# Norming the first key head of a head-attention half on VectorE, behind the row maxima, and leaving ScalarE the second

## The chip, the cores and the metric

The kernel runs on all 8 cores of one Trainium2 chip, each core on two of the 16 sequences, with no exchange between cores. The metric is device microseconds of the slowest core. Five engines matter: TensorE (PE, with its weight loads as PEld), VectorE (DVE), ScalarE (ACT), GpSimd (POOL) and SyncE (SP), each of which works through its own program in order and meets the others at semaphores.

## The reference, cut to what matters

A post-norm decoder layer on x (16 x 128 x 256): a first attention with 32 small heads, then a head attention with 8 groups of heads, then a mixture of 32 experts, each followed by a layer norm. The change lies in the middle part:

```
ln_out = _ln(hidden_states, ln_w, ln_b)
q  = _ln(_fp8_linear_pertensor(ln_out, wq,  wq_scale,  q_in_scale ).reshape(b, s, g, hpg, d), qln_w,  qln_b)
k  = _ln(_fp8_linear_pertensor(ln_out, wk,  wk_scale,  k_in_scale ).reshape(b, s, g, d),      kln_w,  kln_b)
v  =     _fp8_linear_pertensor(ln_out, wv,  wv_scale,  v_in_scale ).reshape(b, s, g, d)
core = _gqa(q, k, v)                     # softmax(q k^T / sqrt(d)) v, 2 query heads to a key head, d = 128
qx = _ln(_fp8_linear_pertensor(ln_out, wqx, wqx_scale, qx_in_scale)..., qxln_w, qxln_b)
kx, vx = jnp.split(cond @ w_kv_x.T, 2)   # kx is normed too
xout = _gqa(qx, kx, vx)
out = _div_clamp_fp8(concat(core, xout), proj_smooth) @ wproj.T * (proj_in_scale * proj_w_scale)
```

Each query head and each key head is normed over its own 128 columns: minus the mean, times the reciprocal of the standard deviation.

## The kernel before, in words

The program has three stages on each core: the first attention, the head attention (function `stage_b`), and the experts (`stage_c`). The head attention is cut into 16 *halves*, numbered 0 to 15. A half is one pair of head groups (4 of them) of one sequence (2 of them), either over the sequence itself (even numbers) or over the context (odd numbers). It has four query heads and two key heads of 128 columns; a row of the 128 partitions is a token.

What one half goes through, with the helper that does it:

- TensorE multiplies the four query heads into one PSUM bank (`project_q`) and the two key heads with their values into another, `bank_kv` (`project_kv`, columns 0 to 255 keys, 256 to 511 values). There are two banks of each kind, used in turn.
- VectorE takes the moments of the six heads (`query_stats`, `key_moments`), GpSimd makes 1/std and -mean/std of them (`roots`).
- ScalarE norms the four query heads (`norm_q`) and the two key heads (`norm_k`) out of PSUM, one instruction a head, and copies the values (`keep_v`).
- TensorE turns them (`turn_q`, `turn_k`), ScalarE copies the turned heads with weight and bias (`keep_q`, `keep_k`), and TensorE makes the scores (`scores`).
- VectorE takes the negative row maxima (`maxima`), ScalarE the exponentials with their sums (`exps`), VectorE the reciprocals of the sums (`sums`), GpSimd the probabilities (`weights`); TensorE turns these (`turn_p`), ScalarE copies them (`keep_p`), TensorE weighs the values (`weigh`).
- VectorE scales the result (`scaled`) and, once in two halves, rounds it to fp8 by a chain of instructions (`rounding_begins`, `rounding_adds`, `rounding_ends`); TensorE multiplies it by the output weights (`out_product`) and VectorE adds that to x (`add_out`).

The order on each engine is written by hand in the helpers named `steady`. One turn H of the loop (2 to 13) mixes four halves: on ScalarE the norms, the values and the kept heads of half H + 1 with the exponentials of half H; on VectorE the maxima and sums of half H with the moments of half H + 3 and the scaling of half H - 1. After the loop a written-out tail finishes halves 14 and 15. Before the loop the two first halves are written out, too.

On ScalarE, in each turn, `norm_k(H + 1)` and `keep_v(H + 1)` stand between `keep_p(H - 1)` and `exps(H)`. On VectorE `maxima(H)` opens the turn. `k_normed` is the semaphore that tells TensorE that both key heads of a half are normed; `max_ready` tells ScalarE that the maxima are there.

Of the kernel before, what the change touches and what calls it, by code (L numbers as in the profile page):

```python
# [12 lines left out]
ALU = mybir.AluOpType  # L13
# [25 lines left out]
def ap_bcast(ap, axis, n):  # L39

    a = ap.unsqueeze(axis)
    shape = list(a.shape)
    shape[axis] = n
    return a.to_broadcast(shape)
# [698 lines left out]
XG, XH, XD = 8, 2, 128  # L743
PAIRS = XG // 2
PH = 2 * XH
# [153 lines left out]
def stage_b(nc, a, sem, sb, banks, xres, ident, e, a_done):  # L899
# [3 lines left out]
    HALVES = 2 * UNITS  # L903
    HEADS = PH + 2
    bank_q, bank_kv = (banks[0], banks[1]), (banks[2], banks[3])
# [5 lines left out]
    st, mv = sb("b_st", [P, 2, HEADS, 6], F32), sb("b_mv", [P, 2, HEADS, 2], F32)  # L911
    nvar, nrstd, nmean, nbias = (sb("b_" + n, [P, 2, HEADS], F32) for n in ("nvar", "nrstd", "nmean", "nbias"))
    normed = sb("normed", [P, 2, HEADS, XD], F32)
# [8 lines left out]
    wc_high = sem("wc_high")  # L922
    f_ready, st_done, var_ready = sem("f_ready"), sem("st_done"), sem("var_ready")
    rstd_ready, b_pool = sem("rstd_ready"), sem("b_pool")
    q_normed, k_normed, v_kept = sem("q_normed"), sem("k_normed"), sem("v_kept")
    turned, q_kept, k_kept = sem("b_turned"), sem("q_kept"), sem("k_kept")
    s_ready, max_ready, exp_done, recip_ready = sem("bs_ready"), sem("max_ready"), sem("exp_done"), sem("recip_ready")
    p_ready, pT_ready, pT_kept = sem("bp_ready"), sem("bpT_ready"), sem("bpT_kept")
# [1 line left out]
    cat_ready, y_ready, y_used = sem("cat_ready"), sem("by_ready"), sem("by_used")  # L930
    b_dve = sem("b_dve")

    pair = lambda h: h // (2 * NB)
    batch = lambda h: h // 2 % NB

# [74 lines left out]
    def split_high(act, gp, c):  # L1010
        act.wait_ge(e.wc_loaded[gp % 2], 16 * (gp // 2 + 1))
        if gp == 1:
            act.wait_ge(a_done, NB)
        if gp >= 2:
            act.wait_ge(f_ready, 2 * 2 * NB * (gp - 1))
        act.activation(wc_h[gp % 2][:, c], e.wc_raw[gp % 2][:, c], ACT.Copy).then_inc(wc_high, 1)

    def scalar(act):
        def norm_q(h):
            s = h % 2  # L1020
            act.wait_ge(rstd_ready, 1 if h == 0 else h + 2)
            for i in range(PH):
                ins = act.activation(normed[:, s, i, :], bank_q[s][:, i * XD:(i + 1) * XD], ACT.Identity,  # L1023
                                     bias=nbias[:, s, i:i + 1], scale=nrstd[:, s, i:i + 1])
            ins.then_inc(q_normed, 1)

        def norm_k(h):
            s = h % 2
            act.wait_ge(rstd_ready, h + 2)
            for i in range(2):  # L1030
                ins = act.activation(normed[:, s, PH + i, :], bank_kv[s][:, i * XD:(i + 1) * XD], ACT.Identity,  # L1031
                                     bias=nbias[:, s, PH + i:PH + i + 1], scale=nrstd[:, s, PH + i:PH + i + 1])
            ins.then_inc(k_normed, 1)

        def keep_v(h):
            act.activation(vv[h % 3][:].rearrange("p g d -> p (g d)"), bank_kv[h % 2][:, 2 * XD:4 * XD], ACT.Copy).then_inc(v_kept, 1)

        def keep_q(h):
            s = h % 2
            act.wait_ge(turned, 2 * h + 1)  # L1040
            act.activation(qT[:].rearrange("p h t -> p (h t)"), T_QP[:], ACT.Identity,  # L1041
                           bias=e.norm_b[:, s:s + 1], scale=e.norm_w[:, s:s + 1]).then_inc(q_kept, 1)

        def keep_k(h):
            s = h % 2
            act.wait_ge(turned, 2 * h + 2)
            act.activation(kT[:].rearrange("p h t -> p (h t)"), T_KO[:, 0:2 * P], ACT.Identity,  # L1047
                           bias=e.norm_b[:, 3 - s:4 - s], scale=e.norm_w[:, 3 - s:4 - s]).then_inc(k_kept, 1)

        def exps(h, heads=range(PH)):  # L1050
            s = h % 2
            act.wait_ge(max_ready, h + 1)
            for i in heads:
                ins = act.activation(probs[:, s, i, :], bank_s[s][:, i * P:(i + 1) * P], ACT.Exp,  # L1054
                                     bias=negmax[:, s, i:i + 1], accum_out=psum_[:, s, i:i + 1])
            if heads[-1] == PH - 1:
                ins.then_inc(exp_done, 1)

        def keep_p(h):
            act.wait_ge(pT_ready, h + 1)  # L1060
            act.activation(pT[:, h % 2].rearrange("p h t -> p (h t)"), T_QP[:], ACT.Copy).then_inc(pT_kept, 1)  # L1061

        def steady(at_end):
            split_high(act, *highs_at[1])
            for H in range(2, HALVES - 2):
                norm_q(H + 1)
                keep_p(H - 1)
                norm_k(H + 1)
                keep_v(H + 1)
                exps(H)  # L1070
                keep_q(H + 1)
                keep_k(H + 1)
                if H in highs_at:
                    split_high(act, *highs_at[H])

            norm_q(HALVES - 1)
            keep_p(HALVES - 3)
            norm_k(HALVES - 1)
            keep_v(HALVES - 1)
            exps(HALVES - 2, range(XH))  # L1080
            keep_q(HALVES - 1)
            keep_k(HALVES - 1)
            exps(HALVES - 2, range(XH, PH))
            exps(HALVES - 1)
            keep_p(HALVES - 2)
            keep_p(HALVES - 1)
            at_end(act)

        h = Stage()
        h.norm_q, h.norm_k, h.keep_v, h.keep_q, h.keep_k, h.keep_p, h.exps = norm_q, norm_k, keep_v, keep_q, keep_k, keep_p, exps  # L1090
        h.steady = steady
        return h
# [30 lines left out]
    def vector(dve):  # L1123
        link = Chain(dve, b_dve).link

        def maxima(h):
            s = h % 2
            dve.wait_ge(s_ready, h + 1)
            dve.tensor_reduce(negmax[:, s], bank_s[s][:].rearrange("p (h k) -> p h k", h=PH), AX_X, ALU.max,  # L1129
                              negate=True).then_inc(max_ready, 1)  # L1130

        def sums(h):
            dve.wait_ge(exp_done, h + 1)
            dve.reciprocal(precip[:, h % 2], psum_[:, h % 2]).then_inc(recip_ready, 1)  # L1134

        def scaled(h):
            s, gp = h % 2, pair(h)
            dve.wait_ge(o_ready, h + 1)
            dve.tensor_tensor(yb[h // 2 % 2][:, s], bank_s[s][:].rearrange("p (h t) -> p h t", h=PH),
                              ap_bcast(e.smooth_r[:, s, gp * PH:(gp + 1) * PH], 2, P), ALU.mult).then_inc(o_used, 1)  # L1140
# [9 lines left out]
        def rounding_adds(U, s=None):  # L1150
            link(dve.tensor_tensor(flat(total, s), flat(yb[U % 2], s), flat(magic, s), ALU.add))
# [4 lines left out]
        def add_out(U):  # L1156
            dve.wait_ge(y_ready, U + 1)
            x = xres[:, U % NB, :]
            dve.scalar_tensor_tensor(out=x, in0=T_KO[:, 0:D], scalar=e.out_scale[:, 0:1],
                                     in1=x, op0=ALU.mult, op1=ALU.add).then_inc(y_used, 1)  # L1160

        def steady(at_end):
            for H in range(2, HALVES - 2):
                rounds, adds = (H - 3) // 2, (H - 5) // 2
                maxima(H)
                if H % 2 == 1 and adds >= 0:
                    add_out(adds)
                scaled(H - 1)
                if H % 2 == 0 and rounds >= 0:
                    rounding_adds(rounds)  # L1170
                sums(H)
                if H % 2 == 1 and rounds >= 0:
                    rounding_begins(rounds)
                if H + 3 < HALVES:
                    query_stats(dve, H + 3)
                if H % 2 == 0 and rounds >= 0:
                    rounding_ends(rounds)
                if H + 3 < HALVES:
                    key_moments(dve, H + 3)

            maxima(HALVES - 2)
            scaled(HALVES - 3)
            rounding_adds(UNITS - 3)
            rounding_ends(UNITS - 3)
            maxima(HALVES - 1)
            sums(HALVES - 2)
            rounding_begins(UNITS - 2)
            sums(HALVES - 1)
            add_out(UNITS - 3)
            rounding_adds(UNITS - 2)  # L1190
            rounding_ends(UNITS - 2)
            scaled(HALVES - 2)
            rounding_begins(UNITS - 1, 0)
            add_out(UNITS - 2)
            at_end(dve, 0)
            rounding_adds(UNITS - 1, 0)
            rounding_ends(UNITS - 1, 0)
            scaled(HALVES - 1)
            rounding_begins(UNITS - 1, 1)
            at_end(dve, 1)  # L1200
            rounding_adds(UNITS - 1, 1)
            rounding_ends(UNITS - 1, 1)
            at_end(dve, 2)
            add_out(UNITS - 1)
# [7 lines left out]
        h = Stage()  # L1212
# [136 lines left out]
    s = Stage()  # L1349
# [503 lines left out]
```

## Time and profile before

| | us |
|---|---|
| median of 3 runs | 262.77 (262.49 to 263.22) |
| the profiled execution, its own time | 263.07 |
| its span on the slowest core (core 1) | 261.2 |
| spans of the other cores | 259.3 to 260.8 |
| busy in the span: PE, DVE, ACT, POOL | 237.2, 184.7, 177.5, 165.2 |

The span is the time from the first to the last instruction on a core; the time of an execution is a little longer than the longest span. The granted clock is the share of TensorE's full clock that the chip let through; its mean was 0.986 to 0.997 over the eight cores. Head attention takes the part of the span from about 57 to 158 us, the loop of `steady` the part from about 70 to 140 us. All rows below are of core 1.

### The profile page before, as it was taken

The page shows a single profiled execution, that of the slowest core. Times are in us where ns is not written, and L with a number is a line of the kernel's source. Part 1 is how long each engine was busy: PE and PEld are TensorE (multiplying, and loading weights), DVE is VectorE, ACT ScalarE, POOL GpSimd, SP SyncE. Part 2 cuts the span into 40 slices and gives each one's busy share as a digit, 9 for nine tenths or more (in the row PEclk, how much of TensorE's full clock was granted, in tenths as well). Part 3 has the DMA queues.
Part 4 walks back from the last instruction along what each step waited for, and adds up shares of the span by engine and source line. Part 5 has one row for each costly group of instructions (what it writes and reads, how often), then busy time and mean ns, then how long its engine had stood idle before and what let it go on. Part 6 is the DMA issues. An engine that isn't in the chain of part 4 may idle for free.

```text
span 261.2 us, 5152 instructions; the slowest of 8 cores (259.3 to 261.2 us)
## 1 busy us (share of the span) xinstructions
PE 237.2 (91%) x1680; PEld 206.9 (79%) x1680; DVE 184.7 (71%) x554; ACT 177.5 (68%) x480; POOL 165.2 (63%) x207
## 2 busy tenths in 40 slices
PE   2879999999899999999996798999999989999991
PEld 0446559799678888798974588999999989999991
DVE  0589558976658898989887784787777765555554
ACT  1149755498999999999999335566775666666620
POOL 4089113675587868855572416969887768888802
PEclk9999999999999999999999899999999999999996
DMA  4744910869715254240013001656676457540001
GB/s 112 179 127 136 205 67 3 247 161 244 241 29 214 74 179 156 87 82 4 0 13 68 3 0 60 178 169 191 191 182 184 130 150 197 177 136 4 0 3 40
DMA packets 11324, 30.16 MB, mean 115 GB/s; under 512 B 2593, under 2 KB 4514, under 8 KB 10658
## 3 DMA queue, kind: packets, MB, share of 16 engines
q1 hardware_dynamic: 9280, 19.53, 26.3%
q0 software_dynamic: 1440, 10.03, 14.2%
q10 hardware_dynamic: 578, 0.27, 0.5%
q8 instruction: 14, 0.23, 0.4%
q14 instruction: 12, 0.10, 0.2%
HBM read 31.66 MB, written 0.26 MB: 122 GB/s over the span
## 4 chain that ended last, share of the span: by engine, by line
PE 46%; ACT 24%; DVE 13%; POOL 7%; issue 4%; POOLq 0%; DVEq 0%; ACTq 0%
ACT sb_b_probs L1054 7%; PE bank L1704 6%; PE bank L1706 6%; PE bank L1705 6%; ACT sb_normed L1023 5%; PE bank L1299 4%; PE bank L1728 3%; PE bank L1730 3%; PE bank L1729 3%; ACT sb_normed L1031 3%; ACT sb_qTb L1041 2%; POOL sb_e_wl L1441 2%; ACT sb_b_pT L1061 2%; ACT sb_kTb L1047 2%; DVE sb_b_st L1102 2%
## 5 line engine op out<-in xcount | busy, mean ns | idle before, releaser
L1441 POOL TENSOR_TENSOR sb_e_wl<-sb_e_raw,sb_e_wh 128x768 fp32r<-128x768 f32 x40 | 74.2, 1863 | 18.2 <-ACT sb_e_wh L1461 15.1
L1704 PE MATMUL bank<-sb_x_h,sb_e_wh 128*128 128x256 f32 x160 | 45.0, 281 | 0.3 <-POOL sb_e_wl L1441 0.3
L1706 PE MATMUL bank<-sb_x_l,sb_e_wh 128*128 128x256 f32 x160 | 44.6, 279 | 0.0
L1705 PE MATMUL bank<-sb_x_h,sb_e_wl 128*128 128x256 f32 x160 | 44.6, 279 | 0.0
L1501 ACT ACTIVATE sb_e_hid_h<-bank 128x256 fp32r<-128x256 f32 x40 | 15.5, 386 | 31.1 <-DVE bank L1630 23.3
L1461 ACT ACTIVATE sb_e_wh<-sb_e_raw 128x768 fp32r<-128x768 f32 x40 | 33.4, 845 | 0.0
L1704 PEld LDWEIGHTS bank<-sb_x_h,sb_e_wh 128*128 128x128 f32 x160 | 30.1, 188 | 0.5 <-issue 0.5
L1705 PEld LDWEIGHTS bank<-sb_x_h,sb_e_wl 128*128 128x128 f32 x160 | 30.0, 188 | 0.0
L1706 PEld LDWEIGHTS bank<-sb_x_l,sb_e_wh 128*128 128x128 f32 x160 | 30.0, 188 | 0.0
L979 POOL TENSOR_TENSOR sb_b_probs<-sb_b_probs,sb_b_precip 128x256 f32<-128x256 f32 x32 | 21.4, 687 | 12.3 <-DVE sb_b_precip L1134 11.6
L1023 ACT ACTIVATE sb_normed<-bank,sb_b_nbias,sb_b_nrstd 128x128 f32<-128x128 f32 x64 | 25.4, 541 | 1.7 <-POOL sb_b_nbias L972 1.7
L1054 ACT ACTIVATE sb_b_probs<-bank,sb_b_negmax 128x128 f32<-128x128 f32 x64 | 23.5, 417 | 4.0 <-DVE sb_b_negmax L1129 4.0
L1564 DVE TENSOR_TENSOR sb_e_hid_l<-bank,sb_e_hid_h 128x256 fp32r<-128x256 f32 x40 | 17.0, 424 | 11.5 <-ACT sb_e_hid_h L1501 11.3
L1728 PE MATMUL bank<-sb_e_wh,sb_e_hid_h 128*128 128x256 f32 x80 | 23.0, 287 | 0.8 <-DVE sb_e_hid_l L1564 0.8
L971 POOL TENSOR_TENSOR sb_b_nrstd<-sb_b_nvar,sb_b_minus_half 128x6 f32<-128x6 f32 (+2 forms) x17 | 22.2, 1308 | 1.4
L1230 PE MATMUL bank<-sb_w,sb_xq_h 128*128 128x512 f32 (+1 forms) x64 | 22.1, 362 | 0.8 <-issue 0.8
L1730 PE MATMUL bank<-sb_e_wh,sb_e_hid_l 128*128 128x256 f32 x80 | 22.7, 283 | 0.0
L1729 PE MATMUL bank<-sb_e_wl,sb_e_hid_h 128*128 128x256 f32 x80 | 22.6, 282 | 0.0
L1231 PE MATMUL bank<-sb_w,sb_xq_l 128*128 128x512 f32 (+1 forms) x64 | 20.3, 338 | 0.0
L1292 PE MATMUL bank<-sb_b_pT,sb_vv 128*128 128x256 f32 x64 | 18.3, 411 | 1.9 <-ACT sb_b_pT L1061 1.9
L1276 PE MATMUL bank<-sb_kTb,sb_qTb 128*128 128x128 f32 x128 | 17.0, 276 | 1.1 <-ACT sb_kTb L1047 1.1
L1488 ACT ACTIVATE sb_e_sg<-bank 128x256 f32<-128x256 f32 x40 | 15.3, 383 | 3.9 <-PE bank L1706 3.9
(205 smaller groups left out, 641.2 us busy)
## 6 DMA issues: line engine op xcount, KB each, us to landing
sb_e_raw<-w_tiles SPq DMA_DIRECT2D x40, 384.0 KB, 3.6
sb_w<-w_pairs POOLq DMA_DIRECT2D x4, 1536.0 KB, 9.3
sb_wc_raw<-wc_pairs SPq DMA_DIRECT2D x4, 512.0 KB, 6.5
sb_wp<-wproj_pairs POOLq DMA_DIRECT2D x4, 512.0 KB, 9.0
sb_sel<-sel POOLq DMA_DIRECT2D x1, 1536.0 KB, 8.0
sb_xT<-xT SPq DMA_DIRECT2D x1, 256.0 KB, 4.1
sb_w_o<-w_oT SPq DMA_DIRECT2D x1, 256.0 KB, 3.3
sb_xres<-x SPq DMA_DIRECT2D x1, 256.0 KB, 7.2
```

The source lines that it names most:

```text
L971: link(pool.tensor_tensor(nrstd[:, s, part], nvar[:, s, part], e.minus_half[:, part], ALU.pow))
L1023: ins = act.activation(normed[:, s, i, :], bank_q[s][:, i * XD:(i + 1) * XD], ACT.Identity, bias=nbias[:, s, i:i + 1], scale=nrstd[:, s, i ...
L1054: ins = act.activation(probs[:, s, i, :], bank_s[s][:, i * P:(i + 1) * P], ACT.Exp, bias=negmax[:, s, i:i + 1], accum_out=psum_[:, s, i:i ...
L1230: pe.matmul(out, e.x_h[:, b, kind, c, :], w8[gp % 2][:, c, cols], start=(c == 0), stop=False)
L1441: pool.tensor_tensor(w_l[k][:], e.raw[t % RAWS][:], w_h[k][:].bitcast(F32), ALU.subtract).then_inc(w_ready, 1)
L1461: act.activation(w_h[k][:], e.raw[t % RAWS][:], ACT.Copy).then_inc(w_high, 1)
L1704: pe.matmul(bank[:, 0:NT], w_h[k][:, col], e.x_h[:, c, :], start=(c == 0), stop=False)
L1705: pe.matmul(bank[:, 0:NT], w_l[k][:, col], e.x_h[:, c, :], start=False, stop=False)
L1706: mm = pe.matmul(bank[:, 0:NT], w_h[k][:, col], e.x_l[:, c, :], start=False, stop=(c == KC - 1))
L1728: pe.matmul(out, hid_h[p][:, own(b)], wd_h, start=(t <= NCH), stop=False)
L1729: pe.matmul(out, hid_h[p][:, own(b)], wd_l, start=False, stop=False)
L1730: mm = pe.matmul(out, hid_l[p][:, own(b)], wd_h, start=False, stop=(chunk(t) or t == TILES - 1))
```

## The change

A new helper on VectorE, `norm_first_k`, norms the first key head of a half out of PSUM in one instruction: minus the mean, times 1/std. It is called for halves 3 to 15, each time right behind the maxima of the half before. `norm_k` on ScalarE norms only the second key head of these halves, and it first waits for a new semaphore, `first_k_normed`, that VectorE's instruction raises. Halves 0 to 2 stay as they were.

```diff
+    SHARED_FROM = 3
...
         def norm_k(h):
             s = h % 2
             act.wait_ge(rstd_ready, h + 2)
-            for i in range(2):
+            if h >= SHARED_FROM:
+                act.wait_ge(first_k_normed, h + 1 - SHARED_FROM)
+            for i in range(0 if h < SHARED_FROM else 1, 2):
                 ins = act.activation(normed[:, s, PH + i, :], bank_kv[s][:, i * XD:(i + 1) * XD], ACT.Identity,
                                      bias=nbias[:, s, PH + i:PH + i + 1], scale=nrstd[:, s, PH + i:PH + i + 1])
             ins.then_inc(k_normed, 1)
...
+        def norm_first_k(h):
+
+            s = h % 2
+            dve.wait_ge(rstd_ready, h + 2)
+            dve.tensor_scalar(normed[:, s, PH, :], bank_kv[s][:, 0:XD], mv[:, s, PH, 0:1], nrstd[:, s, PH:PH + 1],
+                              ALU.subtract, ALU.mult).then_inc(first_k_normed, 1)
+
...
             for H in range(2, HALVES - 2):
                 rounds, adds = (H - 3) // 2, (H - 5) // 2
                 maxima(H)
+                norm_first_k(H + 1)
...
             maxima(HALVES - 2)
+            norm_first_k(HALVES - 1)
             scaled(HALVES - 3)
```

On ScalarE one turn of the loop stood so before, in program order, with the semaphores that a row waits for (`sb_normed` from L1023 is `norm_q`, from L1031 `norm_k`; `sb_vv` is `keep_v`, `sb_b_probs` the exponentials):

```order
L1061 ACTIVATE sb_b_pT<-bank 128x512 [waits bpT_ready]
L1031 ACTIVATE sb_normed<-bank,sb_b_nbias,sb_b_nrstd 128x128 [waits rstd_ready]
L1031 ACTIVATE sb_normed<-bank,sb_b_nbias,sb_b_nrstd 128x128
L1036 ACTIVATE sb_vv<-bank 128x256
L1054 ACTIVATE sb_b_probs,sb_b_psum<-bank,sb_b_negmax 128x128 [waits max_ready]
```

It stands so now (the change's lines are numbered a little higher; L1034 is `norm_k`):

```order
L1064 ACTIVATE sb_b_pT<-bank 128x512 [waits bpT_ready]
L1034 ACTIVATE sb_normed<-bank,sb_b_nbias,sb_b_nrstd 128x128 [waits first_k_normed,rstd_ready]
L1039 ACTIVATE sb_vv<-bank 128x256
L1057 ACTIVATE sb_b_probs,sb_b_psum<-bank,sb_b_negmax 128x128 [waits max_ready]
```

One of the two norms is gone; the other has a second wait, and the copy of the values and the exponentials stand behind it.

On VectorE a turn with an even number opened so before (`sb_b_negmax` are the maxima, `sb_b_y` from L1139 is `scaled`, `sb_b_total` is `rounding_adds`, `sb_b_precip` is `sums`):

```order
L1129 TENSOR_REDUCE sb_b_negmax<-bank 128x4 [waits bs_ready]
L1139 TENSOR_TENSOR sb_b_y<-bank,sb_smooth_r 128x512 [waits bo_ready]
L1151 TENSOR_TENSOR sb_b_total<-sb_b_y,sb_b_magic 128x1024
L1134 RECIPROCAL sb_b_precip<-sb_b_psum 128x4 [waits exp_done,b_dve]
```

It opens so now:

```order
L1132 TENSOR_REDUCE sb_b_negmax<-bank 128x4 [waits bs_ready]
L1139 TENSOR_SCALAR sb_normed<-bank,sb_b_mv,sb_b_nrstd 128x128 [waits rstd_ready]
L1149 TENSOR_TENSOR sb_b_y<-bank,sb_smooth_r 128x512 [waits bo_ready]
L1161 TENSOR_TENSOR sb_b_total<-sb_b_y,sb_b_magic 128x1024
L1144 RECIPROCAL sb_b_precip<-sb_b_psum 128x4 [waits exp_done,b_dve]
```

The new norm (L1139 of the changed kernel) is the second instruction of the turn, between the maxima and the scaling. TensorE, GpSimd and SyncE keep their orders.

## Rows read from the trace of the kernel before

**Rows 1.** The page: busy time, share of the span, instructions of each engine.

```profile
PE 237.2 (91%) x1680; PEld 206.9 (79%) x1680; DVE 184.7 (71%) x554; ACT 177.5 (68%) x480; POOL 165.2 (63%) x207
```

**Rows 2.** Stretches: length, each engine's busy time, PEclk; two turns, two stretches nearer the end.

```profile
118.31:123.48 5.17, 5.10 (x32) 4.04 (x31) 4.68 (x19) 4.66 (x17) 3.23 (x6) 1.00 0.02 3
123.48:129.73 6.25, 6.25 (x45) 5.65 (x44) 5.52 (x21) 6.25 (x22) 3.49 (x6) 1.00 0.00 1
130.00:142.00 12.00, 10.46 (x69) 8.50 (x67) 9.31 (x26) 11.57 (x40) 7.20 (x13) 1.00 0.25 44
142.00:150.00 8.00, 5.09 (x27) 3.61 (x26) 6.50 (x12) 4.08 (x17) 3.09 (x4) 0.87 0.01 2
```

**Rows 3.** ACT in order of time, turns 10 and 11: start, duration, instruction [idle before <-releaser].

```profile
117.27 0.94 ACT L1031 ACTIVATE sb_normed<-bank,sb_b_nbias,sb_b_nrstd 128x128 f32<-128x128 f32 x2
117.96 0.53 ACT L1036 ACTIVATE sb_vv<-bank 128x256 f32<-128x256 f32 x1
119.00 0.37 ACT L1054 ACTIVATE sb_b_probs<-bank,sb_b_negmax 128x128 f32<-128x128 f32 x1 [0.51 <-DVE sb_b_negmax L1129]
...
123.36 0.87 ACT L1031 ACTIVATE sb_normed<-bank,sb_b_nbias,sb_b_nrstd 128x128 f32<-128x128 f32 x2
124.05 0.46 ACT L1036 ACTIVATE sb_vv<-bank 128x256 f32<-128x256 f32 x1
124.31 0.46 ACT L1054 ACTIVATE sb_b_probs<-bank,sb_b_negmax 128x128 f32<-128x128 f32 x1
```

**Rows 4.** DVE in order of time, turns 10 and 11 and the opening of 12.

```profile
118.31 0.66 DVE L1129 TENSOR_REDUCE sb_b_negmax<-bank 128x4 f32<-128x512 f32 x1
118.88 0.68 DVE L1139 TENSOR_TENSOR sb_b_y<-bank,sb_smooth_r 128x512 bf16<-128x512 f32 x1
...
120.61 0.18 DVE L1134 RECIPROCAL sb_b_precip<-sb_b_psum 128x4 f32<-128x4 f32 x1 [0.45 <-ACT sb_b_probs L1054]
...
123.48 0.69 DVE L1129 TENSOR_REDUCE sb_b_negmax<-bank 128x4 f32<-128x512 f32 x1
...
125.22 0.69 DVE L1139 TENSOR_TENSOR sb_b_y<-bank,sb_smooth_r 128x512 bf16<-128x512 f32 x1 [0.38 <-PE bank L1292]
125.95 0.18 DVE L1134 RECIPROCAL sb_b_precip<-sb_b_psum 128x4 f32<-128x4 f32 x1
...
129.73 0.66 DVE L1129 TENSOR_REDUCE sb_b_negmax<-bank 128x4 f32<-128x512 f32 x1
```

**Rows 5.** Stretches from the reciprocal of a turn to the next maxima.

```profile
120.61:123.48 2.87, 2.80 (x19) 2.10 (x18) 2.83 (x14) 2.87 (x8) 1.32 (x3) 1.00 0.03 6
125.95:129.73 3.78, 3.78 (x27) 3.45 (x26) 3.64 (x16) 3.78 (x10) 1.46 (x2) 1.00 0.00 0
```

**Rows 6.** DVE by shape, 60 to 150 us: busy, mean ns | idle before.

```profile
L1102 DVE BATCH_NORM_STATS2 sb_b_st<-bank 128x6 f32<-128x128 f32 x52 | 11.5, 283 | 1.5 <-PE bank L1231 1.3
L1159 DVE SCALAR_TENSOR_TENSOR sb_xres<-bank,sb_out_scale,sb_xres 128x256 f32<-128x256 f32 x6 | 2.9, 479 | 0.9 <-PE bank L1307 0.9
L1134 DVE RECIPROCAL sb_b_precip<-sb_b_psum 128x4 f32<-128x4 f32 x15 | 2.7, 178 | 3.9 <-ACT sb_b_probs L1054 3.7
```

**Rows 7.** PE in order of time: scores of half 11.

```profile
122.39 1.06 PE L1276 MATMUL bank<-sb_kTb,sb_qTb 128*128 128x128 f32 x8
```

**Rows 8.** Maxima on DVE in other turns: 2, 7 and 14.

```profile
71.17 0.69 DVE L1129 TENSOR_REDUCE sb_b_negmax<-bank 128x4 f32<-128x512 f32 x1 [0.29 <-PE bank L1276]
...
100.18 0.69 DVE L1129 TENSOR_REDUCE sb_b_negmax<-bank 128x4 f32<-128x512 f32 x1
...
140.58 0.69 DVE L1129 TENSOR_REDUCE sb_b_negmax<-bank 128x4 f32<-128x512 f32 x1 [1.21 <-PE bank L1276]
```

**Rows 9.** First exponentials on ACT in the same turns.

```profile
72.16 0.46 ACT L1054 ACTIVATE sb_b_probs<-bank,sb_b_negmax 128x128 f32<-128x128 f32 x1
...
101.47 0.45 ACT L1054 ACTIVATE sb_b_probs<-bank,sb_b_negmax 128x128 f32<-128x128 f32 x1
...
141.31 0.37 ACT L1054 ACTIVATE sb_b_probs<-bank,sb_b_negmax 128x128 f32<-128x128 f32 x1
```

More of the change, by code:

```diff
@@ L924, in stage_b @@
     rstd_ready, b_pool = sem("rstd_ready"), sem("b_pool")
-    q_normed, k_normed, v_kept = sem("q_normed"), sem("k_normed"), sem("v_kept")
+    q_normed, first_k_normed, k_normed, v_kept = sem("q_normed"), sem("first_k_normed"), sem("k_normed"), sem("v_kept")
     turned, q_kept, k_kept = sem("b_turned"), sem("q_kept"), sem("k_kept")
```

## The prediction

> **What bounds the kernel now.** I began with the page's line of engines. TensorE is busy for 91% of the span and the next, VectorE, for 71% [rows 1], but such shares mix three stages, and the change touches only the loop of the head attention. So I took one pair of turns out of that loop, an even one (10) and an odd one (11), each from the start of its maxima to the start of the next. They last 5.17 and 6.25 us, 11.42 together [rows 2]. In the odd one TensorE and ScalarE are busy in all of it and VectorE in 5.52 of 6.25; in the even one TensorE in 5.10 of 5.17, VectorE and ScalarE in 4.68 and 4.66. TensorE's ends are modelled, so its share alone does not make it the bound; three engines pass the work round, and one has to see what each waits for.
>
> The orders in time show the ring. ScalarE starts its two key norms for half 11 at 117.27, the copy of the values at 117.96, and then it is out of work: the exponentials of half 10 start at 119.00 after 0.51 us of idle time that ended with VectorE's maxima [rows 3]. VectorE had started these at 118.31 and ended at 118.97 [rows 4]. So in an even turn ScalarE does its key norms in the shadow of a wait that it has anyway, and the exponentials follow the start of the maxima by 0.69 us. In the odd turn the same distance is 0.83 (123.48 to 124.31 [rows 3, 4]), and no idle time is shown: ScalarE's own norms and copy end just when the maxima are there.
>
> What hangs on the exponentials? The reciprocal of their sums starts 1.61 us after them in turn 10 (120.61, after 0.45 us of waiting for ScalarE) and 1.64 in turn 11 (125.95) [rows 3, 4]. From the reciprocal to the next maxima VectorE needs 2.87 and 3.78 us, busy in 2.83 and 3.64 of them [rows 5]. So from the exponentials to the next maxima VectorE's own program takes 4.48 and 5.42 us. A second chain is as long in the even turn: the scores of half 11 start 3.39 us after the exponentials of half 10 (122.39 [rows 7]), last 1.06, and 0.03 us later the maxima start. The ring is: maxima, exponentials, reciprocal, moments and rounding, next maxima. What comes between maxima and exponentials is on it.
>
> **The change part by part.**
>
> *Off ScalarE: one key norm in 13 halves (3 to 15).* Two norms take 0.69 us from the first's start to the copy behind them (117.27 to 117.96 [rows 3]), so one takes 0.345. What this gives is nothing in an even turn, as ScalarE idles there.
>
> *Onto VectorE: one norm of 128 columns out of PSUM, right behind the maxima.* The trace has no such instruction. The nearest by shape and source are the moments of one head, 128 columns out of PSUM: 0.283 us each; bounds are the reciprocal of 128x4, 0.178, and an operation with two tensors of 256 columns, one out of PSUM, 0.479 [rows 6]. I take 0.28, the row with the same columns from the same memory. The Trainium skill has a price, in "VectorE: DVE Perf Modes", section on the TRN2 errata: 120 + 128 cycles at 0.96 GHz, an estimate of 0.26 us; by it the sum below would be 0.3 us lower. VectorE has room for it: behind the maxima it waits 0.45 us in turn 10 and 0.38 in turn 11 [rows 4].
>
> *The wait.* This decides. `norm_k(H + 1)` on ScalarE now waits for VectorE's norm, and that stands behind `maxima(H)`, which needs the scores of half H. Queued behind the waiting instruction are the copy of the values and the exponentials of half H. The work that filled ScalarE's time ahead of the maxima is moved behind them. Step by step, from the start of the maxima in an even turn:
>
> - 0.57 until VectorE starts its next instruction (118.31 to 118.88 [rows 4])
> - 0.28 for the norm
> - 0.03 from VectorE's end to ScalarE's start (118.97 to 119.00)
> - 0.345 for the second norm
> - 0.26 for the copy of the values (124.05 to 124.31 [rows 3])
>
> That is 1.49 us until the exponentials start, against 0.69 now: 0.80 later. In an odd turn the maxima last 0.03 longer (0.69 against 0.66 [rows 4]), so 1.52 against 0.83: 0.69 later. As shown, everything from the exponentials to the next maxima follows without slack, by two chains in the even turn, so the whole delay reaches the next maxima: turns of 5.97 and 6.94 us, a pair of 12.91 against 11.42.
>
> Does TensorE lengthen it further? It waits for `k_normed` in `turn_k`. In an odd turn that comes 1.26 us after the start of the maxima (1.52 less the 0.26 of the copy), with the output product and the weighing of the values ahead of it on TensorE; in an even one there may be a short stop, but the pair of turns has 11.35 us of TensorE's work [rows 2] for 12.91 us, so I cost it at nothing. If that cover were gone it would show as TensorE waiting for line 1034's norm.
>
> *The sum.* The halves 4, 6, 8, 10, 12 look like the even one: 5 x 0.80 = 4.00. The halves 5, 9, 11, 13 look like the odd one: 4 x 0.69 = 2.76. In three halves, 2, 3 and 7, the exponentials come later already, 0.99 us after the maxima at one end (half 2) and 1.29 at the other (half 7) [rows 8, 9], since ScalarE has other work ahead; there the new 1.52 costs 0.53 to 0.23, 3 x 0.38 = 1.14. Half 14, the first of the tail, has 0.73 [rows 8, 9]: 0.79. Together 8.69. The start of the loop still has some slack (maxima 2 waited 0.29 us for TensorE [rows 8]); I take off half of that and predict +8.5 us. Behind the loop the experts need the attention's result, so I let the delay pass to the end in full.
>
> The profiled execution took 263.07 us with a span of 261.2, which becomes 269.7. Its time is 0.3 above the median of the runs, 262.77; from the median: **271.3 us**. The bounds for the new norm, 0.178 and 0.479, move the sum by 13 x -0.10 and 13 x 0.20: 270.0 to 273.9.
>
> **The rivals.**
>
> *ScalarE is relieved (faster).* If VectorE's norm were there before ScalarE gets to its own, 0.345 us would be gained wherever the exponentials follow ScalarE's own work without a wait: halves 2, 3, 5, 7, 9, 11, 13, so 7 x 0.345 = 2.4, 260.4 us. For it speaks that ScalarE is full in the odd turn [rows 2]. Against it: VectorE's norm ends at 118.31 + 0.85 = 119.16, and ScalarE is ready at 117.27, 1.9 us before; in the odd turn 124.36 against 123.36, 1.0 before [rows 3, 4]. It decides once the norm ends 1.0 us earlier, which no place behind the maxima gives. The Trainium skill's rule in "ScalarE: Activation LUTs", section with the rules for kernel authors, would have it this way: plain additions and multiplications belong on VectorE, not ScalarE. Chance 3%.
>
> *The delay is swallowed in the odd turns.* VectorE idles 0.38 us there before the scaling [rows 4], and TensorE has no gap. If the odd turns hid their delay behind these, the even ones with the tail and the start would remain: 4.00 + 0.79 + 0.53 (half 2) = 5.3, about 268.1 us. Against it: the reciprocal stands 1.64 us behind the exponentials in the odd turn and 1.61 in the even one, where it does wait; so it cannot come earlier. Chance 10%.
>
> *It costs more.* The norm takes 0.48: 273.9 us. Or TensorE, which will pause in each turn, is throttled: from 142 to 150 us, busy for 5.09 of 8, it got 0.87 of its clock, a mixture of the two levels 2.4 and 1.2 GHz [rows 2]. From 130 to 142, busy for 10.46 of 12 (87%), it kept 1.00, and 11.35 of 12.91 is 88%. At 0.87 a pair's work of 11.35 would be 13.05, 0.14 over the pair, 0.8 us in six pairs, plus the TensorE pieces on the ring. Also about 273 to 274. Chance 11% together.
>
> *Nothing changes.* The experts could be paced by their own weights and start no later for it. But nothing that they need from the attention is early. Chance 3%: 262.8.
>
> **How the numbers follow.** The forecast, +7.2 to +10, has 73%. The range takes in the two neighbours, from 268.0 to 274.0, and leaves out the two rivals at and below no change and the far tails. Within 0.3% (0.8 us, about what runs of this kernel can tell from no change) lies the last rival: 3%; faster is the first: 3%; slower has the rest, 94%.
>
> **What would show it.** On ScalarE, idle time before the single norm of a key head, some 1.9 us in even and 1.0 in odd turns, ended by VectorE's new line, and none ended by the maxima before the exponentials. On VectorE the new norm at about 0.28 us, the maxima 6.0 and 6.9 us apart, and longer waits before the reciprocal, about 1 us. On TensorE, idle time before the turning of the probabilities in every turn, at a clock still near 1.00. Wrong I would be if the exponentials followed the maxima by less than about 1.3 us, or if a turn grew by less than its exponentials were delayed.

## The result, and the profile after

The changed kernel takes 274.51 us, the median of 4 runs (274.20 to 275.06), against 262.63 (262.28 to 263.22) for the kernel before: a ratio of 1.0452 [1.0426, 1.0479], or +11.9 us. The forecast was +8.5 us and 271.3, with a range up to 274.0. The direction and the delay in the loop came as forecast; the size did not, and the time lies 0.5 us outside the range. Here and below, ratios leave out the executions in which the cores of one die ran at a lower granted clock and the time was several per cent longer.

The page of the changed kernel, its span and its line of engines, which answers to [rows 1]:

```profile
span 272.8 us, 5165 instructions; the slowest of 8 cores (270.0 to 272.8 us)
PE 243.2 (89%) x1680; PEld 209.0 (77%) x1680; DVE 188.3 (69%) x567; ACT 174.0 (64%) x467; POOL 165.3 (61%) x207
```

VectorE has 13 instructions and 3.6 us more, ScalarE 13 and 3.5 us less. Every engine's share of the span has fallen, TensorE's too: nothing became fuller, the engines wait for each other longer. The other rows of the changed kernel in this section are of core 1, as those of before are.

The stretches of turns 10 and 11, from maxima to maxima, which answer to [rows 2] (length, busy time of PE, PEld, DVE, ACT and POOL, granted clock):

```profile
124.27:130.44 6.17, 5.33 (x32) 4.02 (x31) 5.01 (x20) 5.09 (x17) 3.23 (x6) 1.00 0.01 3
130.44:137.49 7.05, 6.66 (x45) 5.66 (x44) 5.74 (x22) 5.19 (x18) 3.49 (x6) 1.00 0.00 1
```

The two turns take 6.17 and 7.05 us where they took 5.17 and 6.25: 13.22 for the pair against 11.42 before and 12.91 forecast. The clock stands at 1.00 in both.

ScalarE in order of time in these turns, which answers to [rows 3]:

```profile
125.35 0.46 ACT L1034 ACTIVATE sb_normed<-bank,sb_b_nbias,sb_b_nrstd 128x128 f32<-128x128 f32 x1 [1.88 <-DVE sb_normed L1139]
125.70 0.37 ACT L1039 ACTIVATE sb_vv<-bank 128x256 f32<-128x256 f32 x1
125.97 0.37 ACT L1057 ACTIVATE sb_b_probs<-bank,sb_b_negmax 128x128 f32<-128x128 f32 x1
...
131.55 0.46 ACT L1034 ACTIVATE sb_normed<-bank,sb_b_nbias,sb_b_nrstd 128x128 f32<-128x128 f32 x1 [1.06 <-DVE sb_normed L1139]
131.90 0.37 ACT L1039 ACTIVATE sb_vv<-bank 128x256 f32<-128x256 f32 x1
132.17 0.37 ACT L1057 ACTIVATE sb_b_probs<-bank,sb_b_negmax 128x128 f32<-128x128 f32 x1
```

VectorE in the same turns, which answers to [rows 4]:

```profile
124.27 0.66 DVE L1132 TENSOR_REDUCE sb_b_negmax<-bank 128x4 f32<-128x512 f32 x1
124.85 0.40 DVE L1139 TENSOR_SCALAR sb_normed<-bank,sb_b_mv,sb_b_nrstd 128x128 f32<-128x128 f32 x1
...
127.58 0.18 DVE L1144 RECIPROCAL sb_b_precip<-sb_b_psum 128x4 f32<-128x4 f32 x1 [1.13 <-ACT sb_b_probs L1057]
...
130.44 0.69 DVE L1132 TENSOR_REDUCE sb_b_negmax<-bank 128x4 f32<-128x512 f32 x1
131.05 0.40 DVE L1139 TENSOR_SCALAR sb_normed<-bank,sb_b_mv,sb_b_nrstd 128x128 f32<-128x128 f32 x1
...
133.71 0.18 DVE L1144 RECIPROCAL sb_b_precip<-sb_b_psum 128x4 f32<-128x4 f32 x1 [0.84 <-ACT sb_b_probs L1057]
...
137.49 0.66 DVE L1132 TENSOR_REDUCE sb_b_negmax<-bank 128x4 f32<-128x512 f32 x1
```

Follow one even turn through both. The maxima start at 124.27. VectorE's norm starts 0.58 later and takes 0.40; 0.10 after its end, at 125.35, ScalarE starts the second norm, having been out of work for 1.88 us; the copy follows after 0.35 and the exponentials after another 0.27, at 125.97. They come 1.70 us behind the start of the maxima, where they came 0.69 behind it before [rows 3, 4]. In the odd turn it is 1.73 against 0.83. From the exponentials the ring goes on as before: 1.61 us to the reciprocal in the even turn and 2.86 from there to the next maxima, which were 1.61 and 2.87 [rows 3 to 5].

### The profile page after: what moved, and what is told of

Its sections match the earlier page's. It is cut to its first block, busy times and chain, and to the rows that moved or that the text cites. A ratio compares the mean times of both kernels' runs of the same rounds, so it can differ in the third digit from the quotient of the medians.

```text
span 272.8 us, 5165 instructions; the slowest of 8 cores (270.0 to 272.8 us)
## 1 busy us (share of the span) xinstructions
PE 243.2 (89%) x1680; PEld 209.0 (77%) x1680; DVE 188.3 (69%) x567; ACT 174.0 (64%) x467; POOL 165.3 (61%) x207
## 4 chain that ended last, share of the span: by engine, by line
PE 51%; DVE 23%; ACT 12%; POOL 6%; issue 4%; POOLq 0%; ACTq 0%; DVEq 0%
PE bank L1716 6%; PE bank L1718 6%; PE bank L1717 6%; ACT sb_b_probs L1057 6%; PE bank L1311 5%; DVE sb_b_st L1105 3%; PE bank L1740 3%; PE bank L1742 3%; PE bank L1741 3%; DVE sb_b_negmax L1132 3%; ACT sb_normed L1034 2%; PE bank L1288 2%; POOL sb_e_wl L1453 2%; DVE sb_b_mv L1119 2%; DVE sb_b_catq L1164 2%
## 5 line engine op out<-in xcount | busy, mean ns | idle before, releaser
L1024 ACT ACTIVATE sb_normed<-bank,sb_b_nbias,sb_b_nrstd 128x128 f32<-128x128 f32 x64 | 24.8, 503 | 1.7 <-POOL sb_b_nbias L973 1.7
L1057 ACT ACTIVATE sb_b_probs<-bank,sb_b_negmax 128x128 f32<-128x128 f32 x64 | 22.8, 377 | 2.0 <-DVE sb_b_negmax L1132 2.0
L1034 ACT ACTIVATE sb_normed<-bank,sb_b_nbias,sb_b_nrstd 128x128 f32<-128x128 f32 x19 | 8.5, 466 | 17.4 <-DVE sb_normed L1139 16.7
L1297 PE MATMUL bank<-sb_ident,sb_b_probs 128*128 128x128 f32 x64 | 13.2, 298 | 5.9 <-POOL sb_b_probs L980 5.1
```

## The experiments

Each time below stands beside runs of the kernel before on the same chip, and the ratio is against those. Expectations were written before the runs. They call an operand that holds one number for each of the 128 rows, such as a mean or a 1/std, a pointer, and a plain constant an immediate. In the short diffs the first experiments start from the kernel before, the others from the changed kernel, as each says.

**The wait alone.** From the kernel before: ScalarE norms both key heads as ever, but from half 3 on it waits for the maxima of the half before. VectorE gets no work.

```diff
             act.wait_ge(rstd_ready, h + 2)
+            if h >= 3:
+                act.wait_ge(max_ready, h)
             for i in range(2):
```

> The kernel before, with nothing moved to VectorE: ScalarE still norms both key heads, but from half 3 on it waits for the maxima of the half before it starts them. Theory (order): what costs is that ScalarE's norm and copy stand behind the maxima. Then the exponentials follow the start of the maxima by 0.66 + 0.03 to 0.09 + 0.69 + 0.26 = 1.64 to 1.70 us, as in the changed kernel (1.70), and the time is that of the changed kernel, 274 us within 1. Rival (VectorE's work): the 13 norms on VectorE, 0.32 us of its time each, are what lengthens the turns; without them the time is that of before, 262.6.

Measured: 274.4 us, a ratio of 1.042 [1.0389, 1.0451], the whole loss of the change. Its ScalarE in one even turn (core 5), where the maxima run from 125.46 to 126.12:

```profile
126.21 0.81 ACT L1033 ACTIVATE sb_normed<-bank,sb_b_nbias,sb_b_nrstd 128x128 f32<-128x128 f32 x2 [1.55 <-DVE sb_b_negmax L1131]
126.91 0.38 ACT L1038 ACTIVATE sb_vv<-bank 128x256 f32<-128x256 f32 x1
127.18 0.38 ACT L1056 ACTIVATE sb_b_probs<-bank,sb_b_negmax 128x128 f32<-128x128 f32 x1
```

```profile
125.46 0.66 DVE L1131 TENSOR_REDUCE sb_b_negmax<-bank 128x4 f32<-128x512 f32 x1
...
128.79 0.18 DVE L1136 RECIPROCAL sb_b_precip<-sb_b_psum 128x4 f32<-128x4 f32 x1 [1.48 <-ACT sb_b_probs L1056]
```

The second fence is VectorE's. The exponentials start 1.72 us behind the maxima, as in the changed kernel. In the changed kernel ScalarE's norm starts 1.08 us behind that start and takes 0.35; here it is 0.75, and the two norms take 0.70. So the loss is the price of the place behind the maxima; which engine does the norm hardly matters there. The rows also show a handover of 0.09 (126.12 to 126.21) with VectorE's new instruction absent: it belongs to ScalarE's norm.

**The work alone.** From the kernel before: a VectorE instruction of 0.40 us behind the maxima, for whose result nobody waits.

```diff
                 maxima(H)
+                spare_work()    # tensor_scalar, 128x256, from SBUF
```

> The kernel before, with an instruction added on VectorE behind the maxima of turns 2 to 14 that nobody waits for: a scaling of 256 columns of a constant out of SBUF with two pointer operands into a spare tile, about 0.40 us, the length of the new norm. ScalarE is as before. Theory (order): VectorE's idle time in the turn (0.45 us before the reciprocal in even turns, 0.18 and 0.38 in odd ones) takes it, 262.6 us within 0.8. Rival (VectorE's work): 13 x 0.32 = 4.2 us on the ring of the turns, 266.8.

Measured: 262.75 us, ratio 0.9988 [0.9974, 1.0002]. One even turn of VectorE (core 3):

```profile
119.15 0.65 DVE L1130 TENSOR_REDUCE sb_b_negmax<-bank 128x4 f32<-128x512 f32 x1
119.72 0.40 DVE L1134 TENSOR_SCALAR sb_spare<-sb_ident,sb_out_scale 128x256 f32<-128x256 f32 x1
...
121.45 0.18 DVE L1139 RECIPROCAL sb_b_precip<-sb_b_psum 128x4 f32<-128x4 f32 x1
...
124.32 0.69 DVE L1130 TENSOR_REDUCE sb_b_negmax<-bank 128x4 f32<-128x512 f32 x1
```

The instruction takes up the idle time that stood before the reciprocal [rows 4], and the turn keeps its 5.17 us. VectorE had the room that the prediction gave it; the work as such costs nothing.

**VectorE's norm ahead of the maxima.** From the changed kernel, the two calls in the other order.

```diff
-                maxima(H)
                 norm_first_k(H + 1)
+                maxima(H)
```

> The changed kernel with VectorE's norm put ahead of the maxima of the same turn, not behind. Theory (order): the exponentials then follow the place where the maxima stood by 0.40 + 0.09 + 0.36 + 0.27 = 1.12 us, against 0.69 (even) and 0.83 (odd) before: 5 x 0.43 + 4 x 0.29 + 0.2 for halves 2, 3 and 7 + 0.4 for half 14 = 3.9 us more than before, 266.5. Rival (any wait of ScalarE for VectorE costs the same, or TensorE's late key heads are the cost): 274.5, as the changed kernel. Rival (VectorE's work alone counts): 266.8 too, so this run is read by its trace: the distance from the maxima to the exponentials and the wait before ScalarE's norm.

Measured: 265.26 us, ratio 1.0074 [1.0046, 1.0101]: about 2 us over the kernel before, where 3.9 were expected. VectorE, one even turn (core 4):

```profile
119.82 0.38 DVE L1139 TENSOR_SCALAR sb_normed<-bank,sb_b_mv,sb_b_nrstd 128x128 f32<-128x128 f32 x1
120.12 0.68 DVE L1132 TENSOR_REDUCE sb_b_negmax<-bank 128x4 f32<-128x512 f32 x1
```

ScalarE's norm starts there at 120.29, while the maxima still run, and the exponentials at 120.91. Most of the loss is gone with the wait for the maxima. What stays is mainly the 0.30 us by which the maxima start later; turns 3 and 7, where ScalarE was late before, gain 0.18 and 0.25 us on core 2 (6.52 to 6.34, 6.67 to 6.42).

**Four forms of the norm.** From the changed kernel; the four forms take turns over the halves. Only the first of them norms the key head by its own numbers.

```diff
+            if h % 4 == 3:   ins = dve.tensor_scalar(own, key, mean, rstd, ALU.subtract, ALU.mult)
+            elif h % 4 == 0: ins = dve.tensor_scalar(own, key, mean, 0.75, ALU.subtract, ALU.mult)
+            elif h % 4 == 1: ins = dve.tensor_scalar(own, key, 0.25, 0.75, ALU.subtract, ALU.mult)
+            else:            ins = dve.tensor_scalar(own, ident[:], mean, rstd, ALU.subtract, ALU.mult)
```

> The changed kernel with the new instruction in four forms by half, to price it: two pointer operands out of PSUM (halves 3, 7, 11, 15), a pointer and an immediate (4, 8, 12), two immediates (5, 9, 13), two pointers with a constant tile of SBUF as source (6, 10, 14). In the last three the numbers normed with are not the head's own. If the pointers make the price of 0.40 us, the immediates' form takes about 0.28 as the moments do and the one with a single pointer lies between; if it is the memory that is read, only the SBUF form is shorter; if it is the kind of instruction, all take 0.40.

Measured, by shape (core 5; busy, mean ns | idle before); the kernel ran once, in 273.17 us:

```profile
L1142 DVE TENSOR_SCALAR sb_normed<-bank,sb_b_mv,sb_b_nrstd 128x128 f32<-128x128 f32 x4 | 1.6, 401 | 0.0
L1144 DVE TENSOR_SCALAR sb_normed<-bank,sb_b_mv 128x128 f32<-128x128 f32 x3 | 1.0, 341 | 0.0
L1148 DVE TENSOR_SCALAR sb_normed<-sb_ident,sb_b_mv,sb_b_nrstd 128x128 f32<-128x128 f32 x3 | 1.0, 336 | 0.0
L1146 DVE TENSOR_SCALAR sb_normed<-bank 128x128 f32<-128x128 f32 x3 | 0.8, 279 | 0.0
```

With two constants the instruction takes 0.28 us, with one operand read per row 0.34, with two 0.40; with two and its source in SBUF instead of PSUM it takes 0.34, that is 0.065 less. The prediction's 0.28 came from the moments [rows 6], which have the columns and the memory of the norm but no such operand.

**The norm with two constants in all 13 halves.** From the changed kernel: `0.25, 0.75` in the place of the mean and 1/std, which leaves out the norming of the first key head by its own numbers.

> The changed kernel, but VectorE's norm subtracts and multiplies by two constants instead of the head's own mean and 1/std, so the first key head of halves 3 to 15 is not normed by its own numbers; place, shape, source and waits are the same. In the run with four forms this form took 281 ns against 402 ns. If the size of this one term is what the forecast missed, and every hundredth of it lies on the ring in all 13 halves, the time falls by 13 x 0.12 = 1.6 us against the changed kernel, to 272.9 us (a ratio of about 1.039 against the kernel before), and the norm to the exponentials is 1.58 instead of 1.70 us behind the start of the maxima. If the surplus came from elsewhere (the clock, TensorE, the handover), the time stays within 0.5 us of the changed kernel's 274.5.

Measured: 272.67 us, ratio 1.0363 [1.0338, 1.0388]. VectorE in one even turn (core 5):

```profile
123.46 0.66 DVE L1132 TENSOR_REDUCE sb_b_negmax<-bank 128x4 f32<-128x512 f32 x1
124.03 0.28 DVE L1139 TENSOR_SCALAR sb_normed<-bank 128x128 f32<-128x128 f32 x1
...
126.64 0.18 DVE L1144 RECIPROCAL sb_b_precip<-sb_b_psum 128x4 f32<-128x4 f32 x1 [1.13 <-ACT sb_b_probs L1057]
```

In this trace (cores 0, 2 and 5) turns 10 and 11 take 6.05 and 6.93 us: each is 0.12 shorter than in the changed kernel, the 0.12 by which the norm is. The ratios of the two kernels differ by 0.0089, 2.3 us; the 1.6 expected lies within what their intervals leave. By the turns, then, the size of this term is on the ring in full.

**The copy of the values ahead of the norm.** From the changed kernel: `keep_v` stands before `norm_k` on ScalarE, and VectorE's norm follows the copy.

```diff
-                norm_k(H + 1)
                 keep_v(H + 1)
+                norm_k(H + 1)
```

> The changed kernel with one swap on ScalarE: the copy of the values of half H + 1 ahead of the single key norm, not behind it; VectorE's norm waits for that copy, which is long done. TensorE gets the normed key heads at the same time as in the changed kernel. Theory (order): the copy then fills time that ScalarE waits anyway, and the exponentials follow the start of the maxima by 1.70 - 0.27 = 1.43 us; 13 x 0.27 = 3.5 us less than the changed kernel, 271.0. Rival (TensorE's late key heads): nothing changes for TensorE, 274.5.

Measured: 271.79 us, ratio 1.0327 [1.0301, 1.0353]. On core 0 two turns take 5.89 and 6.77 us, 0.28 less each than in the changed kernel: the copy behind the wait was on the ring with all of its 0.27. TensorE still stops in even turns for the key heads:

```profile
123.41 0.44 PE L1279 MATMUL bank<-sb_ident,sb_normed 128*128 128x128 f32 x2 [0.76 <-ACT sb_normed L1034]
```

It stopped as long in the changed kernel (core 1):

```profile
125.86 0.44 PE L1278 MATMUL bank<-sb_ident,sb_normed 128*128 128x128 f32 x2 [0.77 <-ACT sb_normed L1034]
```

The stop stayed, and yet the turn became shorter by the whole copy. It therefore does not set the length of the changed kernel's turn, and the prediction was right to cost it at nothing.

**VectorE's norm a half earlier, behind the reciprocal.** From the changed kernel: the norm of half H + 2 follows the sums of half H, so it is ready long before ScalarE wants it.

```diff
                 sums(H)
+                norm_first_k(H + 2)
```

> The changed kernel with VectorE's norm moved a turn ahead: behind the reciprocal of turn H it norms the first key head of half H + 2, so that ScalarE finds it done (only half 3 is normed behind the maxima of turn 2). Theory (order, ring): ScalarE's wait is gone, but VectorE's 0.32 us now lie between reciprocal and next maxima, where it has no idle time: in even turns 5 x 0.32, and up to 5 x 0.1 where it waits for the roots; in odd ones 0.32 less 0.14 that ScalarE's relief gives, 4 x 0.18 less 0.3 in turn 13, which has no moments; near nothing in turns 3 and 7; about 0.3 for turn 2: together some 2.5 us over the kernel before, 265.2. Rival (VectorE has room for it wherever it stands): 262.6 or, with ScalarE's relief, down to 260.4.

Measured: 265.96 us, ratio 1.011 [1.0089, 1.0131]. Two stretches of core 0, an odd and an even turn:

```profile
114.08:120.57 6.49, 6.49 (x48) 5.94 (x47) 5.79 (x23) 5.88 (x20) 3.41 (x6) 1.00 0.41 77
120.57:125.73 5.16, 4.78 (x31) 3.74 (x29) 4.68 (x20) 4.47 (x16) 3.23 (x6) 1.00 0.02 3
```

The wait is gone and the even turn has its old length. The odd turn is 0.27 longer than before on the same core (6.22): ScalarE's exponentials start 0.10 earlier (0.73 behind the maxima), but VectorE's norm now lies between reciprocal and maxima, on its own leg of the ring. Turns 3 and 7 are 1.25 and 1.03 us longer than before, where near nothing was expected. A VectorE instruction of the rounding (line 760) takes 1.37 us in turn 3 where it took 0.72; what slowed it I did not follow.

**TensorE's idle time filled, too much.** From the changed kernel: 14 idle multiplications of the identity before `turn_p(13)`, 10 before `scores(15)`.

```diff
+                else:
+                    pe.wait_ge(v_kept, H + 2)
+                    keep_busy(bank_kv[0], 14)
                 turn_p(H)
...
+            keep_busy(bank_kv[0], 10)
             scores(HALVES - 1)
```

> The changed kernel with idle matmuls of the identity on TensorE in two waits near the end of the head attention: 14 of them ahead of the turning of half 13's probabilities, 10 ahead of the scores of half 15. They change no result. On core 2, whose clock stayed at 1.00 there, the time from the maxima of half 2 to the end of the head attention grew by 10.8 us, on core 7, which fell to 0.73 and 0.72, by 12.4. Theory (clock): what the changed kernel loses beyond 10.8 us comes from TensorE falling to the lower clock in these waits; filled, it stays at 1.00 in the stretch from 148 to 154 us, and the time is about 273.5. Rival: the clock has nothing to do with it, 274.5.

Measured: 274.4 us, ratio 1.0436 [1.0414, 1.0457]; the gain expected was not reached. Two stretches of core 0:

```profile
148.00:154.00 6.00, 5.64 (x47) 5.25 (x46) 3.50 (x6) 4.33 (x14) 0.31 (x1) 1.00 0.00 0
160.00:166.00 6.00, 6.00 (x37) 5.20 (x37) 4.78 (x13) 2.21 (x4) 1.03 (x2) 0.75 0.00 0
```

The clock kept 1.00 from 148 to 154 us on all cores, but on five of them it fell later, from about 159 on, and the filling itself delayed the two turns by 0.77 us against an undisturbed core of the changed kernel (6.92 and 5.22 against 6.47 and 4.90). By its time alone this run decides nothing. Its cores do tell something: from the maxima of half 2 to the end of the head attention the three that kept 1.00 took 100.0 us, the five others 100.6 to 101.0.

**TensorE's idle time filled, and no more than that.** From the changed kernel, four places, cut to the idle time there.

```diff
+                    keep_busy(bank_kv[0], 8)     # before turn_p(13)
...
+            keep_busy(bank_kv[0], 6)             # before scores(15)
...
+            keep_busy(bank_kv[0], 3)             # before turn_p(14)
             turn_p(HALVES - 2)
+            keep_busy(bank_kv[0], 2)
```

> The changed kernel with idle multiplications of the identity on TensorE in four places of the tail, cut to the idle time that an undisturbed core of the changed kernel shows there: 8 before the turning of the probabilities of half 13 (2.0 us idle), 6 before the scores of half 15 (1.66), 3 and 2 around the first turning of half 14 (0.87 and 0.69). At 0.235 us each they delay nothing. If the granted clock costs what the cores differ by, all cores keep 1.00 to 166 us, the tail's turns 13 and 14 take 6.5 and 4.9 us on every core, and the slowest core loses about 1 us: 273.3 us. If the clock is not what lengthens the time, or falls later for it as it did with the longer filling, the time stays at 274.2 to 274.6.

Measured: 272.86 us, ratio 1.0385 [1.0365, 1.0405], below the changed kernel's interval and a little under the 273.3 expected. The next section shows its rows.

**The copy of the values behind the exponentials in odd turns.** From the kernel before, with nothing of the change.

```diff
                 norm_k(H + 1)
-                keep_v(H + 1)
+                if H % 2 == 0:
+                    keep_v(H + 1)
                 exps(H)
+                if H % 2 == 1:
+                    keep_v(H + 1)
```

> The kernel before, without any of the change, but in odd turns ScalarE copies the values of half H + 1 behind the exponentials of half H, not ahead of them. If the distance from maxima to exponentials is what counts, also the other way: in turns 5, 9, 11, 13 it falls from 0.83 to 0.69, 4 x 0.14 = 0.56; in turns 3 and 7 from 1.06 and 1.29 by the copy's 0.26 each. 1.1 us faster than before, 261.6. Rival (ScalarE's order is hidden by TensorE, which is full in the odd turns): 262.6, or slower by the 0.26 us by which the kept query heads come later.

Measured: 261.7 us, ratio 0.9951 [0.9935, 0.9967], a little faster than the kernel before, as expected, and by more than runs scatter. ScalarE and VectorE in one odd turn (core 1), in two fences:

```profile
122.70 0.87 ACT L1031 ACTIVATE sb_normed<-bank,sb_b_nbias,sb_b_nrstd 128x128 f32<-128x128 f32 x2
123.56 0.37 ACT L1054 ACTIVATE sb_b_probs<-bank,sb_b_negmax 128x128 f32<-128x128 f32 x1
```

```profile
122.83 0.69 DVE L1132 TENSOR_REDUCE sb_b_negmax<-bank 128x4 f32<-128x512 f32 x1
```

The exponentials follow the start of the maxima by 0.73 instead of 0.83 us, and the turn shrinks from 6.25 to 6.12. The same distance that the change lengthened is here shortened, and the time follows.

## Why the prediction missed, step by step

The forecast was 3.4 us short. Three of its terms fell short: the norm (0.28 us, measured 0.40), the handover to ScalarE (0.03, measured 0.09), together 2.2 us, and the clock behind the loop, which it left at full speed, some 0.9 us. The last 0.3 us is not placed; the interval of the ratio is 0.7 us to either side. The range held the first two, which give 273.5 us, but not the clock on top of them.

**The ring and the wait: right.** ScalarE idles 1.88 and 1.06 us before the single norm (1.9 and 1.0 were named), VectorE 1.13 and 0.84 before the reciprocal. The wait alone costs what the change costs, the work alone nothing. The delay of the exponentials reaches the next maxima: in the even turn 1.01 later, 1.00 longer. In the odd turn 0.90 later, 0.80 longer; there 0.1 us was given back, since the reciprocal follows the exponentials by 1.54 instead of 1.64. That is a small share of the rival by which odd turns would swallow the delay.

**"0.28 for the norm": the step that failed.** It measured 0.40, and the run with constants shows that the missing 0.12 counts in every half: 13 x 0.12 = 1.6 us. The bounds of 0.178 and 0.479 did hold it. The Trainium skill's formula in "VectorE: DVE Perf Modes", section on the TRN2 errata, gave an estimate of 0.26; the form with two constants measured 0.279, near that, but for the two operands per row that the norm has, the measured 0.40 decides.

**"0.03 from VectorE's end to ScalarE's start": also too small.** It was read off the exponentials; in front of ScalarE's norm it is 0.09 to 0.10, with VectorE's new instruction and without: 13 x 0.06 = 0.8 us. The norm has two operands read per row, the exponentials one, and last 0.46 and 0.37 us. The Trainium skill, "ScalarE: Activation LUTs", section "What ACT_TABLE_LOAD costs", states some 93 ns more for each such operand; the trace's 0.09 between these durations agrees. Whether the later start has the same reason is open: the norm also stands behind two semaphores and the exponentials behind one, and no run varies either.

**The sum on a core at full clock.** Core 2 keeps a clock of 1.00 in both kernels through the end of the head attention. From the maxima of half 2 to the last norm of the head attention (line 374) it took 88.38 us before (71.29 to 159.67). In the changed kernel, VectorE:

```profile
70.56 0.69 DVE L1132 TENSOR_REDUCE sb_b_negmax<-bank 128x4 f32<-128x512 f32 x1 [0.29 <-PE bank L1288]
...
169.72 0.41 DVE L374 TENSOR_SCALAR sb_xres<-sb_xres,sb_ln_mv,sb_ln_rstd 128x256 f32<-128x256 f32 x1 [1.01 <-POOL sb_ln_rstd L367]
```

That is 99.16, or +10.78 us. By the prediction's terms:

| turns | forecast | measured, core 2 |
|---|---|---|
| 4, 6, 8, 10, 12 | 4.00 | 4.95 |
| 5, 9, 11 | 2.07 | 2.73 |
| 13 | 0.69 | 0.82 |
| 2, 3, 7, less half the slack | 1.00 | 1.27 |
| 14 | 0.79 | 1.00 |
| sum | 8.55 | 10.77 |

So 2.2 us of the miss are the two mis-sized terms, 1.6 + 0.8, less the 0.1 that odd turns gave back and with 0.27 more in turn 5. Turn 5 is longer than its fellows because ScalarE's norm starts 0.38 instead of 0.09 behind VectorE's; why is open.

**"At a clock still near 1.00": true in the loop, not behind it.** From 70 to 143 us the clock is 1.00 on every core, before and after. The rest of the loss arises behind that. The prediction had it as a rival, in the wrong place (six pairs of the loop), and it priced norm and clock as alternatives where both came. Stretches of core 1 in the changed kernel:

```profile
142.00:148.00 6.00, 3.95 (x30) 3.25 (x29) 4.76 (x16) 4.93 (x18) 3.67 (x8) 1.00 0.52 87
148.00:154.00 6.00, 4.96 (x22) 4.10 (x22) 3.34 (x7) 3.71 (x13) 0.64 (x1) 0.72 0.01 3
```

The same stretches of core 1 with the idle time filled:

```profile
142.00:148.00 6.00, 5.93 (x45) 5.02 (x44) 4.78 (x18) 4.95 (x18) 3.80 (x7) 1.00 0.47 85
148.00:154.00 6.00, 5.30 (x39) 4.37 (x38) 4.69 (x9) 4.68 (x14) 1.46 (x2) 1.00 0.02 5
```

In the changed kernel TensorE is busy for 3.95 of 6 us and then gets 0.72 of its clock, a mixture of 2.4 and 1.2 GHz. Filled, it is busy for 5.93 and keeps 1.00. Over the cores, the time from the maxima of half 2 to line 374 and the clock from 148 to 154 us:

| core | 0 | 1 | 2 | 3 | 4 | 5 | 6 | 7 | mean |
|---|---|---|---|---|---|---|---|---|---|
| before, us | 89.3 | 89.7 | 88.4 | 88.5 | 89.4 | 88.7 | 88.4 | 88.7 | 88.9 |
| clock | 0.72 | 0.72 | 1.00 | 1.00 | 0.72 | 1.00 | 1.00 | 1.00 | |
| changed, us | 100.8 | 100.3 | 99.2 | 100.3 | 100.3 | 100.6 | 101.1 | 101.1 | 100.5 |
| clock | 0.72 | 0.72 | 1.00 | 0.73 | 0.72 | 0.72 | 0.73 | 0.74 | |
| filled to the idle time, us | 99.2 | 99.3 | 99.2 | 99.2 | 99.2 | 99.2 | 99.2 | 99.2 | 99.2 |
| clock | 1.00 | 1.00 | 1.00 | 1.00 | 1.00 | 1.00 | 1.00 | 1.00 | |

Three cores had lost about 1 us to the clock before; after the change seven lose 1 to 2. On six of these seven the clock is low for longer: its mean from 143 to 166 us is 0.85 there, against 0.93 on core 1 and on the three cores before. With the idle time filled none loses, every core takes as long as core 2, and the run is 1.2 us shorter by the traces' means and 1.8 by the ratios (0.0067 of 262.8). Not all of this is the change's, as the kernel before had lost 0.4 us on the mean of its cores. Net of that the change costs 0.9 by the clock: the means grow by 11.6 us, of which 10.7 is the way from the cores at full clock before (88.5) to the filled ones (99.2). The fall comes with the wait: in the run with the wait alone the clock from 148 to 154 us is 0.72 to 0.75 on all eight cores. Which core the clock falls on is not settled: core 2 was busy for no more (3.76 of 6 us from 142 to 148) and kept 1.00.

**The other rivals.** ScalarE is relieved of 3.5 us and nothing is gained, as the norm left to it waits for VectorE's in every half. The experts did not hide the delay: from line 374 to the end core 1 took 100.3 us before and 100.5 after. The rule of the Trainium skill's "ScalarE: Activation LUTs", in the section with the rules for kernel authors, that additions and multiplications belong on VectorE, did not pay in any place tried, ahead of the maxima and behind the reciprocal included (1.0074 and 1.011). TensorE's pauses were placed wrongly in part: in even turns it stops before the key heads (0.77 us for line 1034) and turns the probabilities without a stop.

## What to carry to other kernels

An instruction that is moved behind a wait costs its place, and with it everything queued behind it; that the engine which takes it over has room does not lower that price. When a chain is summed over many rounds, take each term from a row with the same operands, not only the same shape and memory: here 0.12 and 0.06 us, thirteen times over, were about a quarter of the forecast. Where a change makes TensorE wait near a stretch whose granted clock already falls on some cores, count the clock on the others too.

## What the runs showed of the hardware beyond what was expected

- On VectorE each operand read per row adds 0.06 us to an instruction of 128 columns (279, 341, 401 ns for none, one, two), and the source in PSUM instead of SBUF 0.065 (401 against 336).
- ScalarE starts its norm 0.09 to 0.10 us behind the VectorE instruction that releases it, and the exponentials 0.03 behind theirs; why they differ is not shown.
- With idle multiplications in all four pauses TensorE kept its full clock on all eight cores; with only the first two filled, and longer, it fell on five cores from about 159 us on.
